# Mixing the first FFN's tokens instead of its weights in an eight-core macaron block

## The edit

ScalarE's two copies of a group become two copies scaled for each channel, one by the keys' `mu` and one by the gates'; VectorE adds `(1 - mu) *` the tokens before them, read from PSUM shifted by one, and from a copy of the halo for the first token of each piece. TensorE then makes one product of each kind with the plain weights. VectorE no longer mixes the weights for the first FFN; GpSimd does so for the last FFN, ahead of head 13's work. The lists of TensorE, ScalarE, VectorE and GpSimd are put in another order: on GpSimd the value weights now come before the second normalization's first deviation, and the first two `weight_rests` come between its deviations. `mu` is loaded ahead of the FFN weights.

```diff
--- before.py
+++ after.py
@@ -136,11 +136,13 @@
         X = sb("X", [P, TILES, E])
         XN = sb("XN", [P, TILES, E])
         early = sb("early", [P, 3 * TOKENS])
-        XT = early[:, 0:TOKENS]
-        XP = early[:, TOKENS:2 * TOKENS]
+        XK = early[:, 0:TOKENS]
+        XR = early[:, TOKENS:2 * TOKENS]
         KA = early[:, 2 * TOKENS:3 * TOKENS]
         ffn_w = sb("ffn_w", [P, 5, P])
         mu = sb("mu", [P, 2])
+        mu_prev = sb("mu_prev", [P, 2])
+        halo_T = sb("halo_T", [P, HALO_ROWS])
         bn = sb("bn", [P, TILES, 6])
         mv = sb("mv", [P, TILES, 2])
         var_eps = sb("var_eps", [P, TILES])
...
@@ -335,9 +343,9 @@
             for c in range(CHUNKS):
                 tiles = slice(c * PER_CHUNK, (c + 1) * PER_CHUNK)
                 sp.dma_start(X[:, tiles, :], x_in[:, tiles, :]).then_inc(x_loaded[c], 16)
+            sp.dma_start(mu[:, :], mu_in).then_inc(mu_loaded, 16)
             for place, source in ((FFN_K_PREV, wk_t), (FFN_R_PREV, wr_t), (FFN_V, wv_t)):
                 sp.dma_start(ffn_w[:, place, :], source).then_inc(ffn_weights_loaded, 16)
-            sp.dma_start(mu[:, :], mu_in).then_inc(ffn_weights_loaded, 16)
             for g in range(QUADS):
                 sp.dma_start(w_raw[:, g * 4 * P:(g + 1) * 4 * P],
                              w_in[:, g * 4 * P:(g + 1) * 4 * P]).then_inc(weights_loaded[g], 16)
@@ -461,11 +469,6 @@
                 pool.tensor_tensor(ws[:, 1, g, :], w_raw[:, g * 4 * P:(g + 1) * 4 * P],
                                    ws[:, 0, g, :].bitcast(F32), ALU.subtract).then_inc(weight_rests_ready, 1)
 
-            weight_rests(0)
-            weight_rests(1)
-            norm_scale(1, 0, GROUP_TILES[0], rows_of(1, GROUP_TILES[0][0]))
-
-
             pool.wait_ge(value_weights_loaded, 48)
             pool.tensor_copy(wv_first[:, :], wvo[:, 0, :, 0]).then_inc(value_weights_ready, 1)
             pool.wait_ge(value_weights_ready, 1)
@@ -474,8 +477,10 @@
                                ALU.subtract).then_inc(value_weights_ready, 1)
             pool.wait_ge(value_weights_ready, 2)
             pool.tensor_copy(wvo[:, 0, :, 0], bv[:, :]).then_inc(value_weights_ready, 1)
-
+            norm_scale(1, 0, GROUP_TILES[0], rows_of(1, GROUP_TILES[0][0]))
+            weight_rests(0)
             norm_scale(1, 1, GROUP_TILES[1], rows_of(1, GROUP_TILES[1][0]))
+            weight_rests(1)
             norm_scale(1, 2, GROUP_TILES[2], rows_of(1, GROUP_TILES[2][0]))
             pool.wait_ge(normalized, 6)
             weight_rests(2)
@@ -526,9 +531,22 @@
             pool.wait_ge(pool_queries_stacked, 4 * len(POOL_QUERIES))
             for unit in FIRST_UNITS[3:]:
                 rotate(*unit)
+            def mix_weights():
+
+                for place, m in ((FFN_K, 1), (FFN_R, 0)):
+                    pool.tensor_tensor(ffn_w[:, place, :], ffn_w[:, place + 1, :], mu[:, m:m + 1].to_broadcast([P, P]),
+                                       ALU.mult).then_inc(weights_mixed, 1)
+                for n, place in enumerate((FFN_K, FFN_R)):
+                    pool.wait_ge(weights_mixed, n + 1)
+                    pool.tensor_tensor(ffn_w[:, place + 1, :], ffn_w[:, place + 1, :], ffn_w[:, place, :],
+                                       ALU.subtract).then_inc(weights_mixed, 1)
+
             for h in range(H):
                 if h - 1 in UNIT_AT:
                     rotate(*UNIT_AT[h - 1])
+                if h == H - 3:
+                    pool.wait_ge(gates_ready, 3)
+                    mix_weights()
                 if RAW_HEADS <= h + 2 < H:
                     slot = (h + 2) % K_RING
                     pool.wait_ge(k_loaded[slot], key_loads(h + 2))
@@ -548,19 +566,15 @@
 
         @block.scalar
         def _(act):
-            def operands(g):
+            def scale_tokens(g):
 
                 act.wait_ge(transposed, g + 1)
+                n = BLOCKS if g == 0 else CHUNK
                 if g == 0:
-                    act.activation(XT[:, S:TOKENS], PS[:, 0, 0:BLOCKS], ACT.Copy).then_inc(operands_copied, 1)
-                    act.activation(XP[:, 0:S].rearrange("p (s i j) -> p s i j", i=PER_BATCH, j=PIECE)[:, :, :, 0],
-                                   PS[:, 0, 0:HALOS].rearrange("p (i s) -> p s i", i=PER_BATCH), ACT.Copy)
-                    act.activation(XP[:, S:TOKENS], PS[:, 0, HALOS:HALO_ROWS], ACT.Copy).then_inc(before_copied, 1)
-                else:
-                    act.activation(XT[:, GROUP_COLS[g]], PS[:, g, :], ACT.Copy).then_inc(operands_copied, 1)
-                    act.activation(XP[:, GROUP_COLS[g]].rearrange("p (i j) -> p i j", j=PIECE)[:, :, 1:PIECE],
-                                   PS[:, g, :].rearrange("p (i j) -> p i j", j=PIECE)[:, :, 0:PIECE - 1],
-                                   ACT.Copy).then_inc(before_copied, 1)
+                    act.activation(halo_T[:, :], PS[:, 0, 0:HALO_ROWS], ACT.Copy).then_inc(halos_copied, 1)
+                    act.wait_ge(mu_loaded, 16)
+                act.activation(XK[:, GROUP_COLS[g]], PS[:, g, 0:n], ACT.Copy, scale=mu[:, 1:2]).then_inc(keys_scaled, 1)
+                act.activation(XR[:, GROUP_COLS[g]], PS[:, g, 0:n], ACT.Copy, scale=mu[:, 0:1]).then_inc(gates_scaled, 1)
 
             def weight_heads(g):
                 act.wait_ge(weights_loaded[g], 16)
@@ -593,21 +607,21 @@
 
             act.wait_ge(constants_set, 1)
             act.activation(warm[:, :], eps[0:1, 0:1], ACT.Sigmoid)
-            operands(0)
-            operands(1)
-            weight_heads(0)
+            scale_tokens(0)
+            scale_tokens(1)
+            scale_tokens(2)
             relu_of_keys(0)
             relu_of_keys(1)
-            operands(2)
             gates(0)
-            weight_heads(1)
             gates(1)
             relu_of_keys(2)
+            weight_heads(0)
             gates(2)
+            weight_heads(1)
+            value_outputs(0)
+            value_outputs(1)
             weight_heads(2)
             weight_heads(3)
-            value_outputs(0)
-            value_outputs(1)
             token_heads(0)
             value_outputs(2)
             value_outputs(3)
@@ -734,15 +748,33 @@
                 dve.wait_ge(halo_loaded if g == 0 else x_loaded[g - 1], 16)
                 statistics(0, g, *group(0, g), X)
 
-            def mix_weights():
-                dve.wait_ge(ffn_weights_loaded, 16 * 4)
-                for place, m in ((FFN_K, 1), (FFN_R, 0)):
-                    dve.tensor_scalar(ffn_w[:, place, :], ffn_w[:, place + 1, :], mu[:, m:m + 1], None,
-                                      ALU.mult).then_inc(weights_mixed, 1)
-                for n, place in enumerate((FFN_K, FFN_R)):
-                    dve.wait_ge(weights_mixed, n + 1)
-                    dve.tensor_tensor(ffn_w[:, place + 1, :], ffn_w[:, place + 1, :], ffn_w[:, place, :],
-                                      ALU.subtract).then_inc(weights_mixed, 1)
+            def weigh_previous():
+                dve.wait_ge(mu_loaded, 16)
+                dve.tensor_scalar(mu_prev[:, :], mu[:, :], -1.0, 1.0, ALU.mult, ALU.add).then_inc(mu_prev_ready, 1)
+
+            def add_previous(target, m, g):
+
+                weight = mu_prev[:, m:m + 1]
+                if g == 0:
+                    place = target[:, GROUP_COLS[0]]
+                    return dve.scalar_tensor_tensor(out=place, in0=halo_T[:, HALOS:HALO_ROWS], scalar=weight, in1=place,
+                                                    op0=ALU.mult, op1=ALU.add)
+                pieces = target[:, GROUP_COLS[g]].rearrange("p (i j) -> p i j", j=PIECE)
+                tokens = PS[:, g, :].rearrange("p (i j) -> p i j", j=PIECE)
+                dve.scalar_tensor_tensor(out=pieces[:, :, 1:PIECE], in0=tokens[:, :, 0:PIECE - 1], scalar=weight,
+                                         in1=pieces[:, :, 1:PIECE], op0=ALU.mult, op1=ALU.add)
+                firsts = pieces[:, :, 0].rearrange("p (s i) -> p s i", i=PER_BATCH)
+                halos = halo_T[:, 0:HALOS].rearrange("p (i s) -> p s i", i=PER_BATCH)
+                return dve.scalar_tensor_tensor(out=firsts, in0=halos[:, (g - 1) * PER_CHUNK:g * PER_CHUNK, :],
+                                                scalar=weight, in1=firsts, op0=ALU.mult, op1=ALU.add)
+
+            def mix_keys(g):
+                dve.wait_ge(keys_scaled, g + 1)
+                dve.wait_ge(gates_scaled, g + 1)
+                add_previous(XK, 1, g).then_inc(keys_mixed, 1)
+
+            def mix_gates(g):
+                add_previous(XR, 0, g).then_inc(gates_mixed, 1)
 
             def square_keys(g):
 
@@ -784,14 +816,22 @@
             normalize(0, 0, *group(0, 0), X, XN)
             load_and_measure(2)
             normalize(0, 1, *group(0, 1), X, XN)
-            mix_weights()
+            weigh_previous()
             normalize(0, 2, *group(0, 2), X, XN)
+            dve.wait_ge(mu_prev_ready, 1)
+            dve.wait_ge(halos_copied, 1)
+            mix_keys(0)
```

(40 more changed lines are left out.)

## The program it belongs to

```python
def ffn(x, W_r, W_k, W_v, mu_r, mu_k):          # x: B, T, C
    x_prev = concatenate([zeros(B, 1, C), x[:, :-1, :]], axis=1)
    xr = mu_r * x + (1.0 - mu_r) * x_prev
    xk = mu_k * x + (1.0 - mu_k) * x_prev
    r = sigmoid(xr @ W_r.T)
    k_act = square(relu(xk @ W_k.T))
    return r * (k_act @ W_v.T)

x = x + 0.5 * ffn(layernorm(x))                 # x: 2, 1024, 128
x = x + attention(layernorm(x))                 # 16 heads of 64, rotary, causal
x = x + 0.5 * ffn(layernorm(x))
```

## Where the time went without the edit

| | |
|---|---|
| time before, median of 3 runs (lowest to highest) | 165.15 us (164.95 to 165.17) |
| profiled execution: its own time | 163.72 us |
| span of its slowest core, core 7 | 160.9 us (all cores 159.9 to 160.9) |
| mean granted TensorE clock of the cores | 0.995 to 1.000 |
| busy share of the span: TensorE, VectorE, ScalarE, GpSimd | 94%, 70%, 40%, 47% |
| share of the chain that ended last: TensorE, VectorE, GpSimd | 78%, 11%, 3% |
| gate products of one weight over one tile (two records of TensorE) | 0.22 us in the chain |
| mixing of the weights on VectorE, 8.89 to 9.81 us | 0.47 + 0.49 us |
| squares of group 1 and of group 2 on VectorE, start | 13.16 and 19.24 us |
| second statistics of group 2, end | 23.9 us |

### Profiler output for the unedited kernel

The page is one execution under the profiler, slowest core; times in us unless marked ns, Lnnn a source line. Parts: engine busy times, 40 slices in busy tenths (PEclk is TensorE's granted clock), DMA queues, the critical chain, the costliest instruction groups (busy, mean ns, idle before and its releaser), DMA issues.

```text
span 160.7 us, 3152 instructions; the slowest of 8 cores (159.9 to 160.9 us)
## 1 busy us (share of the span) xinstructions
PE 150.9 (94%) x1065; PEld 126.3 (79%) x1068; DVE 111.8 (70%) x345; ACT 64.4 (40%) x146; POOL 75.6 (47%) x100
## 2 busy tenths in 40 slices
PE   7899998899998899998999999999999999998990
PEld 2257796456667899987999999999999999898470
DVE  1672796998668766969688899966876687625622
ACT  3046176756434324334371342744442443244020
POOL 3644746358866609295997056798252000000200
PEclk9999999999999999999999999999999999999998
DMA  3989992126858104896758935625990000000001
GB/s 73 240 143 310 306 314 60 34 61 135 188 140 186 18 0 96 198 200 169 166 107 178 202 76 139 147 55 110 204 202 14 4 0 4 0 0 0 0 0 34
DMA packets 11716, 18.14 MB, mean 113 GB/s; under 512 B 2235, under 2 KB 7206, under 8 KB 11701
## 3 DMA queue, kind: packets, MB, share of 16 engines
q1 hardware_dynamic: 11701, 17.95, 47.2%
HBM read 8.12 MB, written 1.89 MB: 62 GB/s over the span
## 4 chain that ended last, share of the span: by engine, by line
PE 78%; DVE 11%; POOL 3%; DMA 3%; issue 2%; ACT 1%; SPq 0%; DVEq 0%
PE PS L1151 22%; PE PS L1090 10%; PE PS L1114 8%; PE PS L1062 8%; PE PS L1168 7%; PE PS L965 6%; DVE early L841 3%; DMA X<-in_x 3%; PE PS L1130 3%; PE PS L1002 2%; DVE rt L826 2%; PE PS L959 1%; PE PS L1101 1%; PE PS L1136 1%; PE PS L989 1%
## 5 line engine op out<-in xcount | busy, mean ns | idle before, releaser
L1151 PE MATMUL PS<-early,XN 128*128 128x264 f32 (+7 forms) x256 | 45.6, 312 | 0.0
L841 DVE TENSOR_TENSOR early<-PS,early 128x231 f32<-128x231 f32 (+6 forms) x112 | 32.8, 293 | 11.8 <-PE PS L1101 7.1
L1151 PEld LDWEIGHTS PS<-early,XN 128*128 128x128 f32 x256 | 37.4, 191 | 1.9
L654 ACT ACTIVATE early<-PS 128x496 f32<-128x496 f32 (+1 forms) x48 | 20.6, 502 | 20.4 <-PE PS L1114 20.4
L965 PE MATMUL PS<-filler 128*128 128x512 bf16 x68 | 19.4, 421 | 1.3 <-POOL filler L432 1.1
L638 ACT ACTIVATE early<-PS 128x264 f32<-128x264 f32 x16 | 6.3, 391 | 35.3 <-PE PS L1101 35.3
L1090 PE MATMUL PS<-QS,KS 128*128 128x264 f32 (+3 forms) x96 | 19.6, 305 | 0.0
L826 DVE SCALAR_TENSOR_TENSOR rt<-PS,b_all,rope_k 128x512 f32<-128x512 f32 x24 | 16.7, 743 | 1.5 <-PE PS L1062 1.5
L1114 PE MATMUL PS<-QB,KB 67*128 67x232 f32 (+15 forms) x128 | 17.2, 274 | 0.2 <-DVE QB L856 0.2
L1114 PEld LDWEIGHTS PS<-QB,KB 67*128 67x128 f32 (+1 forms) x128 | 15.7, 190 | 1.2 <-DVE QB L856 0.6
L1168 PE MATMUL PS<-VO,Y 128*88 128x130 f32 x96 | 15.3, 283 | 0.5 <-ACT Y L661 0.5
(11 more groups left out here) (121 smaller groups left out, 233.8 us busy)
## 6 DMA issues: line engine op xcount, KB each, us to landing
KS<-parts_k SPq DMA_DIRECT2D x48, 128.0 KB, 2.4
rope_k<-in_rope_k SPq DMA_DIRECT2D x2, 1024.0 KB, 13.6
q_scratch<-parts_q SPq DMA_DIRECT2D x12, 132.0 KB, 2.5
QS<-q_scratch SPq DMA_DIRECT2D x6, 264.0 KB, 4.3
rt<-in_w SPq DMA_DIRECT2D x4, 256.0 KB, 6.2
KS<-rt SPq DMA_DIRECT2D x8, 128.0 KB, 2.4
QB<-q_scratch SPq DMA_DIRECT2D x3, 264.0 KB, 4.9
rope_q<-in_rope_q SPq DMA_DIRECT2D x1, 528.0 KB, 10.5
```

The source lines that it names most:

```text
L654: act.activation(PT[:, h % 2, PART_START[part]:PART_START[part] + n], PS[:, bank_of(h, part), 0:n], ACT.Exp).then_inc(exps_ready, 1)
L841: dve.tensor_tensor(place, PS[:, bank_of(h, part), start:start + cols_of(b)], place, ALU.max).then_inc(max_steps, 1)
L1151: done = pe.matmul(PS[:, Y_BANK, b * PITCH:NQ], XN[:, b, :], PT[:, h % 2, col:col + cols_of(b)], start=(b == 0), stop=(b == PARTS[2][-1][0]))
```

## Forecast, written ahead of the run

The prediction took GpSimd's gapless row after the value weights to end last and delay the last normalization: 165.15 + 1.15 = 166.3 us, range 165.2 to 167.8. A possible clock loss of 1 to 2 us stayed outside the sum.

## Measured

Slower: a run takes 1.1% more time than it did.

| | before | after |
|---|---|---|
| median of the timed executions, compared together | 165.16 us (164.95 to 165.68) | 167.25 us (166.38 to 167.62) |
| ratio, 95% interval | | 1.0114 (1.0064 to 1.0164) |
| slowest span of the profiled execution | 160.9 us | 165.1 us |
| mean granted TensorE clock of the cores | 0.995 to 1.000 | 0.964 to 0.979 |
| last normalization of the tokens starts (median of the 8 cores) | 24.98 us | 26.00 us |

The change made the kernel slower by 1.1%, about 1.9 us by the ratio. In some executions the cores of one die run at a lower clock than the others; the ratios are taken without those. The range of the forecast, 165.2 to 167.8 us around 166.3, holds the measured time, but the measured shift of the medians, 2.1 us, is nearly twice the 1.15 us of its sum.

A forecast was written before the change was run, and what follows sets the result against it.

The forecast's parts named there:

- the 1.15 us of its sum: Last normalization of the tokens: starts at 26.45 instead of 25.30 us, and everything behind it moves 1.15 us later.
- TensorE would lose about 3.8 us of matmuls, off the path: First FFN on TensorE: half the products go, two key products, eight gate products and the halo's small ones, about 3.8 us.
- 1 to 2 us more are lost: TensorE waits from about 18 to 20.6 us for the value weights; should its granted clock fall, 1 to 2 us more.
- The second group's squares are ready about 2.2 us earlier: VectorE in the first FFN: squares about 2.2 us earlier, second statistics ending near 22.8 us instead of 23.9.
- The value weights land at 18.1 us whatever the FFN does: Load that GpSimd waits for: lands at 18.1 us regardless of the FFN, so GpSimd's work on it starts at 18.15.
- GpSimd's operations then stand in one row, end last: GpSimd from 18.15 us: value weights, deviations and rests without a gap to 26.4, starting the last normalization 1.15 us later.
- the other side: GpSimd's row is shorter than added up, the earlier squares come through, 164.2 us; chance of faster 0.15.
- Nothing behind the first rotation product has slack: From the first rotation products on: nothing in parallel has slack, so they start at 30.35 instead of 29.19, attention with them.
- The mixing on GpSimd at the end is hidden: Weight mixing for the last FFN on GpSimd: hides behind head 13.

## Afterwards

### Why the prediction was right in its time, and where its sum was wrong

The main cause of the measured time is TensorE's clock. The change takes half of the first FFN's matmuls away in a stretch in which TensorE had worked with no gap over 0.6 us, and what comes next (the products of the value weights, and the second transposes) can't begin earlier. TensorE stood still between 16 and 26 us, for 0.4 to 2.5 us at the longest, and the granted clock fell to 1.2 GHz for 3.5 to 10 us on each of the eight cores. With the mixing of the tokens but GpSimd's order of before, the kernel took 1.011 of the time of the kernel before; with 16 fillers of 0.22 us (matmuls whose results nothing reads) in the gaps as well, the clock stayed at 2.4 GHz and it took 0.994, on the same chip. The changed kernel with these fillers took 0.991 there, and without them, on another chip, 1.011. The same fillers in the kernel before, which has no such gaps, cost 1.8%.

The timed executions say the same. In the four of the changed kernel, 3 of 32 cores kept a mean clock of 0.996 or more; their spans are 159.8 to 161.2 us, like those of the kernel before (159.9 to 160.9). The cores at 0.969 or less span 163.2 to 165.8 us. That is no experiment, as the cores that keep the clock may differ in other ways.

Step by step:

- **TensorE would lose about 3.8 us of matmuls, off the path.** They went. That they would matter by their absence was put only as a condition behind the sum ("1 to 2 us more are lost", should the clock fall). This is a step that failed: a term of the sum was left out of it. The clock fell on all eight cores, and from the last normalization to the first rotation product it now takes 4.9 to 5.8 us instead of 3.8. In medians over the cores the rotation starts 2.46 us later: 1.02 us of it ahead of the last normalization and 1.44 us behind it. The condition's "1 to 2 us" was the right size; it belonged into the sum. The Trainium skill says of the cause (TensorE: Matmul & The Clock Gate, Part 1) that the array is gated to 1.2 GHz when it has been idle and runs at 2.4 GHz when it is busy. The trace agrees for the fall, with 1.00 ahead of the gap and 0.50 behind it, but not simply for the return: one core stayed at 0.50 for 10 us in which TensorE was shown busy throughout.
- **The second group's squares are ready about 2.2 us earlier, and the second statistics end near 22.8 us instead of 23.9.** The squares came 2.1 us earlier in the median (16.8 instead of 18.9 us). The statistics did not: they end at 24.6 us instead of 23.6, a microsecond later than before.
- **The value weights land at 18.1 us whatever the FFN does.** This was wrong. The row it was read from was one of two cores on which GpSimd waited for them at all; on the others GpSimd came later than they did. In the changed kernel, where GpSimd waits for them on every core, its first copy starts at 14.4 to 18.2 us.
- **GpSimd's operations then stand in one row, end last, and start the last normalization 1.15 us later.** The row ran as added up on two cores (normalization at 26.39 on one, 26.45 forecast), and the median delay is 1.02 us. That the two agree so well is luck in part. On the other six cores the value weights came early, the last normalization started from 0.6 us earlier to 2.2 us later, and what delayed it was a cause that the forecast lacked: VectorE's residual additions, whose two inputs both lie in SBUF, stood still while GpSimd subtracted or split weights. They took 1.03 to 1.94 us instead of 0.28 and 0.69, and on three of the six the normalization of the halo's eight rows took 1.03 instead of 0.30. (On one of the six the clock had been low from about 7 to 11 us too.) Operations of VectorE that read PSUM beside the same GpSimd operation kept their length (0.65 us for the squares, beside 0.69 before). The Trainium skill states it (SBUF — State Buffer, section "SBUF: two separate sides"): VectorE and GpSimd share a pair of ports as an exclusive lock, which a VectorE operation with two SBUF inputs needs too. The trace agrees: the additions of 128 rows end 0.55 us behind the GpSimd operation beside which they began, those of 8 rows about 0.14 us. Nor did the row end last: the chain that ended last passes GpSimd's third deviation on no core. It goes through VectorE's additions and statistics on five, the slowest among them, and through the value weights and their products on three.
- **With a shorter row on GpSimd, the early squares come through and the kernel is faster, at 164.2 us.** This was the other side, and it did not come. Its condition, value weights over 1 us earlier than 18.15 us, was met on six of the eight cores, and the kernel was slower all the same. With GpSimd's order of before put back, the last normalization started at 25.0 us, no earlier than before: on five of eight cores the addition took 2.3 us beside GpSimd. That kernel was as slow as the whole change (1.011), and what brought its time down was the fillers.
- **Nothing behind the first rotation product has slack.** Right: span less its start is 131.4 to 131.8 us before, and 131.7 to 132.3 us after on the cores that keep the clock.
- **The mixing on GpSimd at the end is hidden.** No row of the slowest core's chain names it.

Why the time fell inside the range all the same: 1.15 us and the condition's 1 to 2 us make 167.3 to 168.3 us, and the range reached to 167.8. The measured 2.1 us are also less than the two profiles make of it, whose slowest spans differ by 4.2 us. The profiled execution of the kernel before, 163.72 us, was a short one with no dip of the clock ahead of 130 us. Two more took 165.14 and 165.20 us, with slowest spans of 162.6 and 162.5 us. They show a dip to 0.79 at 54 to 62 us on one and on two cores, worth about 1.6 us, and one more on another core ahead of 18 us. The changed kernel has the dip at 54 to 62 us too, on three cores. By this reading a part of the clock's cost is in both medians; no run separates it.

What stays open: what GpSimd's order costs by itself. Alone in the kernel before it measured 1.0012 (0.9964 to 1.0060). It moves the last normalization by a microsecond in the filled kernels, but their times, 0.991 with it and 0.994 without, don't tell it apart. Nor is the standing still of VectorE timed by itself; the traces show it, and no run took it away alone. Nor is it known which standstill lowers the clock: one core lost it with none over 0.4 us between 16 and 26 us, and in the kernel with the mixing alone one core kept it through 1.9 us. On the chip on which the filled change measured 0.991, the kernel before itself ran at a mean clock of 0.98 (no trace shows where it lost it there), and the changed kernel without fillers was not run there. So that ratio does not show that the filled change beats a kernel before that keeps its clock: at full clock the cores of the filled change span 161.5 to 162.7 us, against 159.9 to 160.9.

### What to carry to other kernels

Matmuls taken from a stretch in which TensorE is busy throughout are no gain if what comes next waits for something else, and may be a loss: count the gap that they leave, and look at the granted clock behind it on every core, not on the slowest alone. A few dummy matmuls in such a gap paid here and cost time where there was none (0.983 of the time in one kernel, 1.018 in the other). When work is moved or reordered on GpSimd, set its long SBUF operations against VectorE's operations with two SBUF inputs: here the two did not run side by side.

### What the runs showed of the hardware that was not expected

- Once the clock had fallen it stayed low for long although TensorE was shown busy in full: on core 5 of the changed kernel five stretches of 2 us, from 22 to 32 us, have TensorE busy for 2.00 of 2.00 us at 0.50 (0.51 in the last).
- The waiting goes both ways: a GpSimd copy of 8 columns lasts 0.18 to 0.21 us alone. When it starts while a VectorE addition is running it ends about 0.05 us behind the addition, and lasts up to 0.61 us.
- The time at which one and the same small DMA lands, behind the other loads, differs by nearly 4 us between the cores of one execution (GpSimd's wait for it ended at 14.43 to 18.23 us).
